# Keys scaled after the rotation, query roots in pieces, two page turns a step, first batch gathered early

## What was changed

Keys are now rotated as queries are, unscaled, and GpSimd adds the two halves. ScalarE then multiplies the rotated row, head by head, by the reciprocal root, one step later, and takes a step's root at the end of the step. The query roots are spread over the steps of the first value group. That group turns two halves of pages in each step, the last group none. In the last group GpSimd copies batch 0's pages, and the sync engine loads its new keys and the first half of its queries; `attend` starts without these.

```diff
-        rootq, y0q, vyq, rstdq = (squares[:, i, ...
+        rootq, y0q, vyq, rstdq = (nn[:, i, ...
+        def turns(g, t):
+            if g < GQK:
+                return [(g - GQ) * NT + t]
+            return [GK * NT + 2 * t, GK * NT + 2 * t + 1] if g == GQK else []
 # sync engine
+                sp.wait_ge(rsq_step, 4 + 4 * BT)
+                sp.dma_start(keep["kg0"][:, NPP]..., kn_s[:, 0:1]...).then_inc(k0_full, 16)
+                sp.dma_start(keep["qb0"]..., q_s[:, 0:1, 0:HK // 2]...).then_inc(k0_full, 16)
+                for g in range(GQK + 1, GQK + GV):
+                    group(g, "v", None, False)
+                sp.wait_ge(k0_full, 2 * 16)
 # ScalarE
+                def scale_k(n):
+                    a.wait_ge(rr_done, NQ + n + 1)
+                    a.wait_ge(rs_step, 4 * n + 4)
+                    for h in range(4):
+                        at = slice(HD * h, HD * (h + 1))
+                        scaled = nc.scalar.activation(rr[:, n % 4, at], rr[:, n % 4, at], ACT.Copy,
+                                                      scale=rstd[:, n % 2, h:h + 1])
+                    scaled.then_inc(kr_done, 1)
...
-                        if kind == "k":   # the root, right behind the square
-                            ...
-                        if kind == "v" and g == GQK and t == 0:
-                            a.wait_ge(ss_done, NQK)
+                        if kind == "k" and s == NQ:
+                            a.wait_ge(ss_done, NQ)
                             nc.scalar.activation(rootq, ssq[:, :], ACT.Sqrt, bias=eps[:, :]).then_inc(rootq_done, 1)
+                        if kind != "q" and NQ < s <= NQK:
+                            scale_k(s - NQ - 1)
...
                         if kind != "q":
-                            k_copy(g, t)
+                            for n in turns(g, t):
+                                k_copy(n)
                         if t % 2 == 0 and more(g):
                             w_hi(g + 1, t // 2)
                         transposes_of(g, t, kind, q_out)
+                        if kind == "k":
+                            a.wait_ge(ss_done, s + 1)
+                            ge(a, rs_step, 4 * (s - NQ) - 4)
+                            nc.scalar.activation(root[:, t % 2, :], ss[:, t % 2, :], ACT.Sqrt, bias=eps[:, :])\
+                                .then_inc(root_done, 1)
 # VectorE
-                def q_roots():
+                def q_root_step(t):
+                    if t == 0:
+                        dve.wait_ge(rootq_done, 1)
+                        step(nc.vector.reciprocal(y0q, rootq), 1)
+                    if t == 1:
+                        ...   # two steps of the correction
+                    if t == 2:
+                        ...   # the third
+                    if t >= BT:
+                        b = t - BT
+                        ...   # four of the 16 copies to q_rstd
...
-                        elif kind == "q":
+                        else:
                             ...   # m1 = pp * tabA, m2 = swapped pp * tabB, then pj_read: now for keys too
+                            if kind == "q":
+                                sum_squares(ssq...)
+                            else:
+                                sum_squares(ss[:, i, :], i)
+                        if t % 2 == 0 and more(g):
+                            w_lo(g + 1, t // 2)
+                        if kind == "k":
                             ...   # reciprocal and the three steps of the correction, as before
-                            nc.vector.tensor_tensor(four(nn[:, i, :]), four(pp[:, t % NP, :]), rstd..., ALU.mult)
-                        if kind == "k":
-                            nc.vector.tensor_tensor(four(m1[:, i, :]), four(nn[:, i, :]), tabA..., ALU.mult)
+                        if isinstance(g, int) and g == GQK:
+                            q_root_step(t)
 # GpSimd
-                        if kind == "k":
-                            for dst, src in ((0, HH), (HH, 0)):
-                                nc.gpsimd.tensor_tensor(four(m2...), four(nn...), tabB..., ALU.mult)
                         nc.gpsimd.tensor_tensor(rr[:, t % 4, :], m1[:, i, :], m2[:, i, :], ALU.add).then_inc(rr_done, 1)
+                pool.wait_ge(rsq_step, 4 + 4 * BT)
+                pool.wait_ge(kt_done, NTURN)
+                for n in range(NPP):
+                    copy_page(nc, keep, keep["kg0"], n, numbers[n]).then_inc(page0_copied, 1)
+                pool.wait_ge(page0_copied, NPP)
 # TensorE
                     s = g * NT + t
-                    pe.wait_ge(rr_done, s + 1)
+                    ...   # keys: kr_done, queries: rr_done
-                            turn_k(g, t)
+                            for n in turns(g, t):
+                                turn_k(n)
 # attend
-                load_new_keys(0, 0)
-                load_q(0, 0)
...
-                gather_keys(0, 0)
                 load_v(0, 0)
```

More of the change, by code:

```diff
@@ L103, in ffn_up @@
         bTl = sb("bTl", [P, 2, 2 * RQ, P], F32R)
-        adst = sb("adst", [P, 2, RQ, P])
+        adst = keep["qb0"][:, :, :].rearrange("p (i q) m -> p i q m", i=2)
         adT = sb("adT", [P, 2, RQ, P])
@@ L669, in qkv @@
         ssq = sb("ssq", [P, NT * GQ * 4])
-        rootq, y0q, vyq, rstdq = (squares[:, i, NT * GQ * 4 * n:NT * GQ * 4 * (n + 1)] for i in range(2) for n in range(2))
+        rootq, y0q, vyq, rstdq = (nn[:, i, NT * GQ * 4 * n:NT * GQ * 4 * (n + 1)] for i in range(2) for n in range(2))
         rstd = sb("rstd", [P, 2, 4])
@@ L697, in qkv @@
         eps_set, sq_done, root_done, rs_step = sem("eps_set"), sem("sq_done"), sem("root_done"), sem("rs_step")
-        m1_done, m2_done, rr_done = sem("m1_done"), sem("m2_done"), sem("rr_done")
+        rr_done, kr_done = sem("rr_done"), sem("kr_done")
+        k0_full, page0_copied = sem("k0_full"), sem("page0_copied")
         ss_done, rootq_done, rsq_step = sem("ss_done"), sem("rootq_done"), sem("rsq_step")
@@ L730, in transposes_of @@
                 fn(g - 1, NT - LAG + t)
-        def turn_of(g, t):
-            return (g - GQ) * NT + t
-        assert (GK + GV) * NT == PAGES // 4 * 2
+        def turns(g, t):
+            if g < GQK:
+                return [(g - GQ) * NT + t]
+            return [GK * NT + 2 * t, GK * NT + 2 * t + 1] if g == GQK else []
+        NTURN = PAGES // 4 * 2
+        assert (GK + 2) * NT == NTURN and GV > 1
         with nc.Block() as block:
@@ L798, in group @@
                                 load_o(2 * g + 2 + i, i, 4 * g + 2 * i + 2)
[L799 to L802, removed]
+                        if kind != "q":
+                            for n in turns(g, t):
+                                j = n // 2
+                                if n % 2 == 1 and j + 2 < PAGES // 4:
+                                    load_k(j + 2, j % 2, 2 * j + 2)
                         if t % 2 == 0 and load:
@@ L815, in _ @@
                 group(GQK, "v", None, False)
-                for g in range(GQK + 1, GQK + GV):
-                    group(g, "v", None, False)
                 for i in range(2):
@@ L820, in _ @@
                     sp.wait_ge(qs_done[i], 16 * NQK // 2)
+                sp.wait_ge(rsq_step, 4 + 4 * BT)
+                sp.dma_start(keep["kg0"][:, NPP].rearrange("p h s -> p (h s)"),
+                             kn_s[:, 0:1].rearrange("d o x -> d (o x)")).then_inc(k0_full, 16)
+                sp.dma_start(keep["qb0"][:, :, :].rearrange("p g n -> p (g n)"),
+                             q_s[:, 0:1, 0:HK // 2].rearrange("d o g x -> d (o g x)")).then_inc(k0_full, 16)
+                for g in range(GQK + 1, GQK + GV):
+                    group(g, "v", None, False)
+                sp.wait_ge(k0_full, 2 * 16)
+                for i in range(2):
                     sp.wait_ge(vs_done[i], 16 * GV * NT // 2)
@@ L830, in o_copy, with k_copy @@
                     nc.scalar.activation(wo[:, i, half, :], ptk[:, half, :], ACT.Copy).then_inc(ot_done, 1)
-                def k_copy(g, t):
-                    n = turn_of(g, t)
+                def k_copy(n):
                     j, half = n // 2, n % 2
@@ L917, in sum_squares @@
                     nc.vector.tensor_reduce(dst, four(squares[:, i, :]), mybir.AxisListType.X, ALU.add).then_inc(ss_done, 1)
-                def q_roots():
+                def q_root_step(t):
                     step = lambda ins, n: (ins.then_inc(rsq_step, 1), dve.wait_ge(rsq_step, n))
[L922 to L929, removed]
+                    if t == 0:
+                        dve.wait_ge(rootq_done, 1)
+                        step(nc.vector.reciprocal(y0q, rootq), 1)
+                    if t == 1:
+                        step(nc.vector.scalar_tensor_tensor(vyq, ssq[:, :], EPS, y0q, ALU.add, ALU.mult), 2)
+                        step(nc.vector.scalar_tensor_tensor(vyq, vyq, -0.5, y0q, ALU.mult, ALU.mult), 3)
+                    if t == 2:
```

(62 more changed lines are left out.)

## The computation

```python
x = x + lora_ffn(x, ...)                       # gated FFN with low-rank adapters chosen per batch
q, k, v = x @ Wq.T, x @ Wk.T, x @ Wv.T         # 32 batches x 32 tokens; 32 query heads, 8 key heads of 128
q, k = rmsnorm(q, q_norm_w), rmsnorm(k, k_norm_w)   # t * rsqrt(mean(t*t) + 1e-6) * w, per head
q, k = rope(q, pos), rope(k, pos)              # pos = cache_seqlens + 0..31
kc = k_cache[block_table]                      # 16 pages of 32 keys for each batch, out of 64 pages
vc = v_cache[block_table]
probs = softmax(mask(q @ concat(kc, k).T * 128 ** -0.5))
x = x + (probs @ concat(vc, v)) @ Wo.T
```

## Where the time went without the edit

| | us |
|---|---|
| median of 3 runs | 1644.84 (1644.74 to 1647.22) |
| profiled execution, its own time | 1644.88 |
| span of its profile | 1643.1 |
| TensorE busy (share of the span) | 1554.7 (95%) |
| VectorE busy | 905.0 (55%) |
| ScalarE busy | 705.3 (43%) |
| GpSimd busy | 487.1 (30%) |

### Profiler output for the unedited kernel

How to read it: one execution, slowest core, us unless ns; L and a number is a source line. 1 busy time by engine, 2 the same in 40 slices (tenths; PEclk the granted TensorE clock), 3 DMA queues, 4 the chain that set the end, 5 groups by cost and what they waited for, 6 DMA issues and landing times. The chain is left out here.

```text
span 1643.1 us, 28390 instructions
## 1 busy us (share of the span) xinstructions
PE 1554.7 (95%) x8798; PEld 1298.6 (79%) x8798; DVE 905.0 (55%) x2332; ACT 705.3 (43%) x1786; POOL 487.1 (30%) x869
## 2 busy tenths in 40 slices
PE   7799999898999999978899999899999999979999
PEld 6677777444888888766699999899989999968887
DVE  4211111522666666862677777777777777723334
ACT  3212120101444444433466666566656666622322
POOL 1100000000333334730655554455445545200000
PEclk9899999998999999989899999999999999989999
DMA  4300020002456565456455555455545555464441
GB/s 161 83 26 25 25 81 1 30 32 78 147 180 190 166 194 178 148 161 215 159 186 185 191 183 189 150 194 181 192 146 185 182 192 192 153 218 154 154 154 52
DMA packets 168995, 234.51 MB, mean 143 GB/s; under 512 B 21051, under 2 KB 111323, under 8 KB 167708
## 3 DMA queue, kind: packets, MB, share of 16 engines
q1 hardware_dynamic: 149740, 164.69, 31.4%
q0 software_dynamic: 18432, 67.12, 12.2%
q10 hardware_dynamic: 688, 1.07, 0.2%
HBM read 174.10 MB, written 58.72 MB: 142 GB/s over the span
## 5 line engine op out<-in xcount | busy, mean ns | idle before, releaser
L1353 PE MATMUL pS<-kg,qb 128*128 128x288 f32 (+1 forms) x1024 | 284.8, 401 | 31.2 <-POOL kg L1242 18.6
L1261 ACT ACTIVATE pr<-pr,nmax 128x544 f32<-128x544 f32 x256 | 192.0, 750 | 236.7 <-DVE nmax L1309 231.9
L1376 PEld LDWEIGHTS pO<-pT,vg 128*128 128x128 f32 x2048 | 269.4, 192 | 13.4 <-ACT pT L1270 0.3
L1376 PE MATMUL pO<-pT,vg 128*128 128x128 f32 x2048 | 270.6, 275 | 0.2 <-ACT oo L1278 0.2
L1309 DVE CUSTOM_DVE_ANT_0 pr<-pS,mask,rstd_b 128x544 f32<-128x544 f32 x256 | 200.7, 784 | 80.0 <-PE pS L1353 69.3
L1353 PEld LDWEIGHTS pS<-kg,qb 128*128 128x128 f32 x1024 | 176.4, 192 | 69.0 <-DVE nmax L1309 21.8
L1242 POOL COPY kg<-kc 128x256 f32 x512 | 195.0, 431 | 86.8 <-PE pS L1353 82.2
L1073 PE MATMUL pp<-wTh_q,xh 128*128 (+1 forms) x384 | 160.5, 418 | 11.9 <-DVE qvo L943 7.5
L1362 PE MATMUL pP<-ident,pr 128*128 128x128 f32 x1024 | 160.5, 279 | 0.3 <-DVE pTn L1330 0.3
L1075 PE MATMUL pp<-wTh_q,xl 128*128 (+1 forms) x384 | 152.2, 396 | 0.0
L1074 PE MATMUL pp<-wTl_q,xh 128*128 (+1 forms) x384 | 152.0, 396 | 0.0
(11 more groups left out here) (182 smaller groups left out, 2633.8 us busy)
## 6 DMA issues: line engine op xcount, KB each, us to landing
q_s<-qvo SPq DMA_DIRECT2D x64, 256.0 KB, 2.3
qb<-q_s SPq DMA_DIRECT2D x64, 256.0 KB, 4.2
o_s<-oo SPq DMA_DIRECT2D x32, 512.0 KB, 5.5
o_in<-o_s SPq DMA_DIRECT2D x16, 1024.0 KB, 9.7
vn<-v_s SPq DMA_DIRECT2D x192, 64.0 KB, 2.7
on<-in_L_cond_Wo_dram SPq DMA_DIRECT2D x16, 512.0 KB, 4.8
wo_s<-wo SPq DMA_DIRECT2D x16, 512.0 KB, 3.5
kn<-in_L_cond_k_cache_dram SPq DMA_DIRECT2D x16, 512.0 KB, 4.2
```

The lines of the kernel that those rows point to most:

```text
L1261: nc.scalar.activation(pr[:, k % 4, 0:NKEY], pr[:, k % 4, 0:NKEY], ACT.Exp, bias=nmax[:, i:i + 1], scale=-1.0, accum_out=total[:, i:i + 1] ...
L1353: mm = nc.tensor.matmul(pS_keys[:, keys], qb[h // HH][:, h % HH, :], kg[m % 2][:, first_page:end_page, h, :], start=True, stop=True)
L1376: nc.tensor.matmul(out, vg[m % 2][:, c, HD * h:HD * (h + 1)], pT[:, i, P * c:P * (c + 1)], start=(c == 0), stop=False)
```

## On the chip

New time over old: 0.9859, so faster.

The changed kernel took 1622.72 us (median of 4 runs, 1620.11 to 1624.02) beside 1645.07 us before: a ratio of 0.9859, 95% interval 0.9842 to 0.9876, that is 20.4 to 26.0 us less. The prediction was 1623 us, between 1614 and 1630 us.

The account below looks back on a forecast made before the run. The prediction took TensorE to bound the projection phase, held up in three places; savings of 4.5 + 9 + 7.9 = 21.4 us, all on TensorE's path, gave 1623 us, between 1614 and 1630 us.

Parts of the forecast that it names:

- Key steps: 4.5 us forecast: 16 key steps of the projection phase: about 6.7 us are waits on VectorE, of which 4.5 us is taken as saved.
- an undisturbed step for 3.87 us: Key steps: a late value step's 3.21 us plus more transposes makes about 3.87 us, against 4.29 us each before.
- 6.7 us of waits on VectorE: 16 key steps: of their 68.6 us, roughly 6.7 us are TensorE waiting on VectorE.
- The 0.66 us that it added for further transposes: Key steps: a second set of four transposes and half a third raise 3.21 us to about 3.87 us.
- kept a third back: Key steps: 4.5 us taken of roughly 6.7 us, as VectorE and ScalarE together need an estimated 3.3 to 4.1 us a step.
- rotation now frees the product before the roots: Key steps: after the change, rotation releases the product ahead of the roots; the saving is taken as 4.5 us.
- Value steps: 9 us forecast: First value steps: query roots cost 7.54 us of waiting, then a 0.54 clock; in pieces they fit VectorE's idle time, saving 9 us.
- the 1 to 2 us forecast: Value steps: page loads, 512 KB each step, issued behind the value stores, may come 1 to 2 us late at first.
- Start of the attention: 7.9 us forecast: Attention start: with pages, query and new keys in place, the first scores can start with the stage, saving 7.9 us.
- The idle time at the end of the value stores: Before the attention: the 4 us for the last value stores remain.
- 21.4 us were forecast: Whole kernel: 4.5 + 9 + 7.9 = 21.4 us saved, all on TensorE's path, giving about 1623 us.
- The way to a slower kernel: Projection: 5 us scaling-root-correction loop and 5.5 us first-group value steps add 11 and 13 us: about 1650 us; slower chance 0.02.

## Afterwards

### Why the prediction was right

**The main cause.** The change saved 22.35 us (1645.07 to 1622.72 us), because TensorE, which the other engines had held up in three places, lost less time there: 7.1 us less in the 16 key steps, where GpSimd's multiplications had pushed its addition over VectorE's small corrections; 9.4 us less in the value steps, where VectorE had taken all query roots at once; 7.9 us less at the start of the attention, where the scores had waited for copied pages. Their sum in the traces, 24.4 us, lies within the measured interval of 20.4 to 26.0 us.

**Key steps: 4.5 us forecast, 7.1 us measured, and for another reason.** The prediction took an undisturbed step for 3.87 us and counted 6.7 us of waits on VectorE. The size was right: afterwards the 16 steps take 61.6 us, 3.85 us each, with TensorE never idle. (The 0.66 us that it added for further transposes fit: eight take 1.04 us where four take 0.60 us. Of the 7.1 us, 2.9 us had shown as idle time of TensorE; the rest is busy time that is now shorter, 65.7 to 61.6 us.) It then kept a third back, because VectorE and ScalarE together might need up to 4.1 us a step; nothing of that showed. And it gave as the reason that rotation now frees the product before the roots. This step failed. With the keys done wholly as before, the product freed behind the roots, and only GpSimd's two multiplications cut from 64 columns to 4, the stretch took 61.6 us as well, against 68.7 us with them whole; and the kernel took 1622.61 us. With two multiplications (0.74 us each) added to GpSimd's work in the changed kernel, where the product is freed early, the stretch took 69.0 us. So what counts is when GpSimd's addition runs. Behind two multiplications of some 0.97 us it lay over VectorE's small corrections, and in 15 of the 16 steps one of them began under it and ended 0.01 to 0.03 us after it: over the 16 steps they took 514 and 604 ns in the mean before, 188 and 162 ns after. Some 0.8 us a step came from this on VectorE, where the step of the whole kernel fell by 0.44 us and TensorE became the bound.

The Trainium skill, "SBUF — State Buffer", section "Who interferes with whom", states the rule: a VectorE instruction with two SBUF inputs contends with a GpSimd instruction that reads SBUF, as its second input comes through a read interface that the two share; the shared ports are an exclusive lock, and the order of issue decides who is blocked. The traces agree: in the kernel before, for one, the addition ended at 667.42 us and the correction that had begun under it, with both its inputs in SBUF, at 667.44 us. The same section says that a VectorE instruction with at most one SBUF input does not contend, outside its 2-port modes. That fits too: the sum of squares, with one SBUF input, ran under a GpSimd multiplication before (at 665.32 us) and under the addition after (at 701.01 us), and took 676 ns in the mean both times, where the first half of the rotation, with both inputs in SBUF, took 769 ns before and 687 ns when the multiplications beside it were narrow.

**Value steps: 9 us forecast, 9.4 us measured.** The wait for the query roots (7.54 us) and the low clock behind it (0.54 of full speed in a window of 5 us) are gone, as forecast. Single parts are smaller than the sum: with the roots taken at once in the changed kernel the way to the first scores was 4.9 us longer, with a wait of 3.69 us. With only the keys' path put back it was 768.46 - 711.28 = 57.2 us, 1.0 us longer. Both parts together are worth 10.5 us: in the changed kernel with the page turns alone put back to one a step, these steps took 55.0 us, and in the kernel before 65.6 us. So some 4.6 us go to the two jointly, as the earlier end of the key work leaves VectorE time for the roots. The row numbers that VectorE makes just ahead of them are an example; they took 3.15 us beside GpSimd before and 1.42 us after. The page loads came late once, by 0.85 us, less than the 1 to 2 us forecast, but two page turns a step cost 1.1 us in all, which leaves the 9.4 us.

**Start of the attention: 7.9 us forecast, 7.9 us measured.** In the changed kernel with the pages copied at the start of the stage the scores waited those 7.9 us again. The idle time at the end of the value stores also stayed, 4.67 us, and the half clock (0.50) behind it.

**The sum.** 21.4 us were forecast and 24.4 us found in the traces; the key steps make up most of the difference. The first trace of before was some 3 us short in the attention (858.0 us; 861.6 us in the second, 861.4 us in the changed kernel), which is why the spans differ by 22.6 us only. That the forecast of 1623 us came within 0.3 us of the measured time is therefore luck in part: the saving of the key steps was put 2.6 us too low, and scatter among executions of the same size hid it. The way to a slower kernel, a loop of scaling, root and correction at 5 us a step, did not come; with GpSimd's load put back it was nearer, with 4.3 us a step.

### What to carry to other kernels

Where VectorE looks slow, compare the means of its smallest operations in two stretches, and lay GpSimd's operations beside the long ones: an end shared to 0.02 us points to the cause, and moving or shortening the GpSimd work may be all that is needed. Two parts of a change that feed the same engine do not add up when each is undone alone; undo them together as well. A gain at a stage's start is safe when the next joint of both traces has kept it: VectorE began the second batch 22.9 us after the first instruction of the attention where it had been 30.8 us, still 7.8 us nearer.

### What was not expected of the hardware

- An operation of VectorE on 4 elements a partition took 0.16 us alone and up to 1.29 us under an addition of GpSimd, ending with it to 0.03 us; with multiplications of GpSimd added to the changed kernel, the mean of 13 such operations was 991 ns.
- Two executions of the same kernel differ by 2.3 us in a single batch of the attention (20.5 and 22.8 us, most batches 20.15 us), and so by more than some of the effects looked for.
- With a wait of 3.69 us at the first value steps the granted clock showed 0.84 and 0.82 in two windows of 5 us, means between full speed and half speed; with the wait of 0.85 us for a page load it stayed at 1.00.
